# A layer norm moved beside the ternary products, and mixing inputs projected two blocks ahead

### Which function is being tuned?

```python
x = x + ffn(_layernorm(x), W1, b1, W2, b2)      # ternary: gelu(h @ t(W1) + b1) @ t(W2) + b2
xp = _layernorm(x)                              # the layer's input
x = x + mixing(xp)

def mixing(x, ...):                             # all three steps see the same x
    normed = layernorm(x, ln1_g, ln1_b)         # a norm of the norm
    r = normed @ Wr + br
    alpha = sigmoid(r[..., 0:1])
    halt = sigmoid(r[..., 1:2] + step_bias[step])            # step = 0, 1, 2
    xs, z = split(normed @ Win_ssm)
    ssm_out = (silu(conv4(xs) + cb) * sigmoid(z)) @ Wout_ssm
    attn_out = attention(normed) @ Wout * sigmoid(normed @ Wgate)
    blended = ls1 * ((1 - alpha) * ssm_out + alpha * attn_out)
    ...                                         # experts, then a sum over the steps, weighted by halt
```

### What does the change do?

`phase_twice_normed` is removed. A new class `TwiceNorm` is given to `phase_ffn` as its norm: it takes one set of statistics a block, works out the root of the variance and the product of both norms' factors on GpSimd, and writes the rows normalised once (`once`, added to `X`) and twice (`xn`, transposed into `XT`). On VectorE the order in each turn is: normalise the block two back, add the product of the block one back, take that block's statistics. The constants of the attention are made in the same stage. `phase_mix_inputs` is rewritten: TensorE projects two blocks ahead, buffers of the convolution and the gates are doubled, the router's weights are widened to five columns ahead of the loop, ScalarE scales the output product, GpSimd scales the attention gate, and the halting weights are worked out once at the end. The removed lines of the mixing stage stand in the kernel above.

```diff
...
 class Norm:
+    lag = ()
@@ -297,6 +298,74 @@
         ins.then_inc(self.e["logits_read"].sem, 1)
+class TwiceNorm(Norm):
+    lag = (1, 1, 2)
+    def __init__(self, k, bank, scale, shift, once):
+        super().__init__(k, 4, bank, scale=scale, shift=shift)
+        self.once = once
+        self.mv2, self.vare2, self.rstd2, self.twice, self.var2 = k.carve((2, 4, 2), (2, 4), (2, 4), (2, 4), (4,),
+                                                                          base=k.scr[:, 4000:4100])
+    def stats(self, dve, it):
+        k, mv = self.k, self.mv2[:, it % 2, :, :]
+        for j in range(4):
+            dve.bn_stats(k.stats[:, j, :], self.rows(it, j))
+        dve.drain()
+        for j in range(4):
+            dve.bn_aggr(mv[:, j, :], k.stats[:, j, :])
+        dve.drain()
+        dve.tensor_scalar_add(self.vare2[:, it % 2, :], mv[:, :, 1], LN_EPS).then_inc(self.e["var_ready"].sem, 1)
+    def pool_rstd(self, pool, it):
+        pool.wait_ge(self.e["var_ready"].sem, self.e["var_ready"].at(it))
+        half, rstd = self.k.neghalf[:, 0:4], self.rstd2[:, it % 2, :]
+        pool.tensor_tensor(rstd, self.vare2[:, it % 2, :], half, ALU.pow)
+        pool.drain()
+        pool.tensor_tensor(self.var2, self.mv2[:, it % 2, :, 1], rstd, ALU.mult)
+        pool.drain()
+        pool.tensor_tensor(self.var2, self.var2, rstd, ALU.mult)
+        pool.drain()
+        pool.tensor_scalar(self.var2, self.var2, LN_EPS, None, ALU.add)
+        pool.drain()
+        pool.tensor_tensor(self.var2, self.var2, half, ALU.pow)
+        pool.drain()
+        pool.tensor_tensor(self.twice[:, it % 2, :], self.var2, rstd, ALU.mult).then_inc(self.e["rstd_ready"].sem, 1)
+    def normalise(self, dve, it):
+        k, h = self.k, it % 2
+        dve.wait_ge(self.e["rstd_ready"].sem, self.e["rstd_ready"].at(it))
+        if it:
+            dve.wait_ge(self.e["turned"].sem, self.e["turned"].at(it - 1))
+        for j in range(4):
+            ins = dve.tensor_scalar(k.xn[:, j, :], self.rows(it, j), self.mv2[:, h, j, 0:1], self.twice[:, h, j:j + 1],
+                                    ALU.subtract, ALU.mult)
+        ins.then_inc(self.e["xn_ready"].sem, 1)
+        for j in range(4):
+            dve.tensor_scalar(self.once[:, it * 4 + j, :], self.rows(it, j), self.mv2[:, h, j, 0:1],
+                              self.rstd2[:, h, j:j + 1], ALU.subtract, ALU.mult)
+        dve.drain()
+        xb = k.X[:, 4 * it:4 * it + 4, :]
+        dve.tensor_tensor(xb, xb, self.once[:, 4 * it:4 * it + 4, :], ALU.add)
+        dve.drain()
+def staged_by(lag, order, eng, n, body, late):
+    for it in range(n + max(lag)):
+        def stages(it=it):
+            for s in order:
+                if 0 <= it - lag[s] < n:
+                    late(it - lag[s], s)
+        if it < n:
+            body(it, stages)
+        else:
+            stages()
...
+    lag = ln.lag if ln else ()
...
+        if lag:
+
+            staged_by((2,), (0,), pe, NBLK, lambda it, stages: body(it, lambda s: stages() if s == 0 else None), late)
+        else:
+            over_staged(pe, NBLK, body, late, 2)
 
...
+        if lag:
+            staged_by((2,), (0,), act, NBLK, lambda it, stages: body(it, lambda s: stages() if s == 0 else None), late)
+        else:
+            over_staged(act, NBLK, body, late, 2)
 
...
-        over_staged(dve, NBLK, body, late, 3)
+        if lag:
+            staged_by(lag, (2, 0, 1), dve, NBLK, lambda it, stages: stages(), late)
+        else:
+            over_staged(dve, NBLK, body, late, 3)
 
     def pool(pool):
         if ln:
-            over(pool, NBLK, lambda it: ln.pool(pool, it))
+            if lag:
+                for it in range(NBLK):
+                    ln.pool(pool, it)
+            else:
+                over(pool, NBLK, lambda it: ln.pool(pool, it))
         if consts:
             consts.pool(pool)
...
-def phase_mix_inputs(k, xp, ssm, gate, wsum, rest):
+def phase_mix_inputs(k, ssm, gate, wsum):
...
-    e = k.signals(NBLK, xs_ready=1, xz_ready=1, nat_in=1, z_gate=1, g_gate=1, r_biased=1, r_kept=1,
-                  conv_ready=1, conv_gate=1, ssm_in=1, ssm_out=1, ssm_read=1, gg_used=1)
-    xs, c, sg, zg, u, gg, r, al, hl, tm = k.carve(
-        (512,), (512,), (512,), (512,), (512,), (4, 128), (4, 4), (4, 1), (3, 4), (4, 4))
+    e = k.signals(NBLK, xz_ready=1, nat_in=1, z_gate=1, g_gate=1, r_biased=1, r_kept=1, conv_ready=1, conv_gate=1, ssm_in=1,
+                  ssm_out=1, ssm_read=1, gg_used=1)
+    c, sg, zg, u, gg, share, wr, br, hl = k.carve(
+        (2, 512), (512,), (2, 512), (2, 512), (4, 128), (32, 5), (5,), (5,), (3, 32))
+    router_set = k.sem("router_set")
...
+    def pe(pe):
+        pe.wait_ge(router_set, 1)
+        def project(it):
+            wait(pe, "conv_ready", it - 1)
+            pe.matmul(ps[:, 0, :], w["win"][:, 0:P], k.XT[:, cols(it)], start=True, stop=True)
+            wait(pe, "z_gate", it - 1)
+            pe.matmul(ps[:, 1, :], w["win"][:, P:2 * P], k.XT[:, cols(it)], start=True,
+                      stop=True).then_inc(e["xz_ready"].sem, 1)
+        def natural(it):
+            wait(pe, "g_gate", it - 1)
+            wait(pe, "r_biased", it - 1)
+            for j in range(4):
+                x = k.XT[:, BLK * it + j * P:BLK * it + j * P + P]
+                pe.matmul(ps[:, 2, j * P:(j + 1) * P], x, w["wgate"], start=True, stop=True)
+                ins = pe.matmul(ps[:, 3, 5 * j:5 * j + 5], x, wr, start=True, stop=True)
+            ins.then_inc(e["nat_in"].sem, 1)
+        def mix(it):
+            wait(pe, "ssm_in", it)
+            wait(pe, "ssm_read", it - 1)
+            for j in range(4):
+                ins = pe.matmul(ps[:, 4, j * P:(j + 1) * P], u[:, it % 2, j * P:(j + 1) * P], w["wssm"], start=True, stop=True)
+            ins.then_inc(e["ssm_out"].sem, 1)
+        for it in range(-2, NBLK):
+            if there(it + 2):
+                project(it + 2)
+                natural(it + 2)
+            if there(it):
+                mix(it)
+    def act(act):
+        def gates(it):
+            wait(act, "xz_ready", it)
+            wait(act, "ssm_in", it - 2)
+            act.activation(zg[:, it % 2, :], ps[:, 1, :], ACT.Sigmoid).then_inc(e["z_gate"].sem, 1)
+            wait(act, "nat_in", it)
+            wait(act, "gg_used", it - 1)
+            act.activation(gg, tiles4(ps[:, 2, :]), ACT.Sigmoid).then_inc(e["g_gate"].sem, 1)
+            wait(act, "r_biased", it)
+            act.activation(share[:, tl(it), :], share[:, tl(it), :], ACT.Sigmoid).then_inc(e["r_kept"].sem, 1)
+        def conv_gate(it):
+            wait(act, "conv_ready", it)
+            wait(act, "ssm_in", it - 1)
+            act.activation(sg, c[:, it % 2, :], ACT.Sigmoid).then_inc(e["conv_gate"].sem, 1)
+        def keep(it):
+            wait(act, "ssm_out", it)
+            for j in range(4):
+                t = 4 * it + j
+                ins = act.activation(ssm[:, t, :], ps[:, 4, j * P:(j + 1) * P], ACT.Identity, scale=share[:, t, 4:5])
+            ins.then_inc(e["ssm_read"].sem, 1)
+        for it in range(-1, NBLK):
+            if there(it + 1):
+                gates(it + 1)
+            if there(it + 1):
+                conv_gate(it + 1)
+            if there(it):
+                keep(it)
...
+        for it in range(NBLK):
+            wait(pool, "g_gate", it)
+            wait(pool, "r_kept", it)
+            pool.tensor_tensor(gate[:, tl(it), :], gg, share[:, tl(it), 0:1].broadcast_to([P, 4, P]),
+                               ALU.mult).then_inc(e["gg_used"].sem, 1)
+        dve.tensor_copy(wr[:, 0:1], w["wr"][:, 0:1])
+        dve.tensor_copy(wr[:, 1:4], w["wr"][:, 1:2].broadcast_to([P, 3]))
+        dve.tensor_scalar(wr[:, 4:5], w["wr"][:, 0:1], -1.0, None, ALU.mult)
+        dve.tensor_copy(br[:, 0:1], w["br"][:, 0:1])
+        dve.tensor_tensor(br[:, 1:4], w["br"][:, 1:2].broadcast_to([P, 3]), w["sb"], ALU.add)
+        dve.tensor_scalar(br[:, 4:5], w["br"][:, 0:1], -1.0, None, ALU.mult)
+        dve.drain().then_inc(router_set, 1)
+        def conv(it):
+            wait(dve, "xz_ready", it)
+            wait(dve, "ssm_in", it - 2)
+            dve.drain()
+            conv_taps(dve, two(c[:, it % 2, :]), two(ps[:, 0, :]), w["cw"], w["cb"])
+        def biased(it):
+            wait(dve, "nat_in", it)
+            dve.tensor_tensor(share[:, tl(it), :], ps[:, 3, 0:20].rearrange("p (j n) -> p j n", n=5), row4(br, 4),
+                              ALU.add).then_inc(e["r_biased"].sem, 1)
+        def gated(it):
+            wait(dve, "conv_gate", it)
+            dve.tensor_tensor(c[:, it % 2, :], c[:, it % 2, :], sg, ALU.mult)
+            dve.drain()
+            wait(dve, "z_gate", it)
+            wait(dve, "ssm_out", it - 2)
+            dve.tensor_tensor(u[:, it % 2, :], c[:, it % 2, :], zg[:, it % 2, :], ALU.mult).then_inc(e["ssm_in"].sem, 1)
+        for it in range(-1, NBLK):
+            if there(it + 1):
+                conv(it + 1)
```

(107 more changed lines are left out.)

### Where does the old version spend its time?

The page is one execution under the profiler, slowest core; times in us unless marked ns, Lnnn a source line. Parts: engine busy times, 40 slices in busy tenths (PEclk is TensorE's granted clock), DMA queues, the critical chain, the costliest instruction groups (busy, mean ns, idle before and its releaser), DMA issues. The chain is left out here.

```text
span 2248.1 us, 47845 instructions
## 1 busy us (share of the span) xinstructions
PE 1625.8 (72%) x16593; PEld 1155.2 (51%) x16593; DVE 1229.2 (55%) x3424; ACT 827.0 (37%) x1562; POOL 524.9 (23%) x718
## 2 busy tenths in 40 slices
PE   2877999996189968799967164888878388331982
PEld 1644666664044436588745043545545288221881
DVE  4654677775634347455532666677775343543334
ACT  1422455654011115344322021555554277100661
POOL 3111011111000004433100210122332255355551
PEclk9988899998599979899969566798897599555996
DMA  3000222220099990000010000222220222211224
GB/s 154 1 2 9 64 57 57 56 58 11 0 168 164 165 122 1 2 3 3 3 57 2 0 0 21 63 62 62 65 69 28 86 76 75 72 51 38 73 76 129
DMA packets 146576, 123.83 MB, mean 55 GB/s; under 512 B 16865, under 2 KB 135521, under 8 KB 145601
## 3 DMA queue, kind: packets, MB, share of 16 engines
q1 hardware_dynamic: 137728, 103.30, 22.6%
q0 software_dynamic: 8640, 17.78, 2.4%
HBM read 32.73 MB, written 54.60 MB: 39 GB/s over the span
## 5 line engine op out<-in xcount | busy, mean ns | idle before, releaser
L1312 DVE TENSOR_REDUCE small<-ps 128x8 f32<-128x1024 f32 (+1 forms) x256 | 310.5, 1222 | 128.5 <-PE ps L1082 73.3
L1226 ACT ACTIVATE scr<-ps 128x1024 f32<-128x1024 f32 x256 | 262.2, 1024 | 253.0 <-PE ps L1057 121.6
L239 POOL TENSOR_TENSOR rstd<-vare,neghalf 128x4 f32<-128x4 f32 (+1 forms) x88 | 79.4, 902 | 685.9 <-DVE vare L218 685.8
L1095 PE MATMUL ps<-scr 128*32 128x256 f32 x2048 | 176.0, 419 | 0.2 <-ACT scr L1226 0.2
L2559 POOL DMA_INDIRECT results<-scr x142 | 136.2, 959 | 152.1 <-DVE scr L2550 66.4
L1044 PE MATMUL ps<-scr_r 32*128 32x256 f32 x1024 | 138.3, 349 | 43.6 <-issue 24.5
L1044 PEld LDWEIGHTS ps<-scr_r 32*128 32x128 f32 x1024 | 83.9, 199 | 164.5 <-issue 94.7
L2489 PE MATMUL ps<-scr 128*128 128x128 f32 x1136 | 155.1, 281 | 2.5 <-ACT scr L2516 2.1
L1075 PE MATMUL ps<-scr_r 32*128 32x256 f32 x1024 | 140.3, 357 | 20.5 <-DMA scr_r<-scr_r 17.0
L2541 DVE TENSOR_TENSOR scr<-ps,scr 128x256 f32<-128x256 f32 x142 | 60.3, 425 | 157.5 <-ACT scr L2531 127.7
L2489 PEld LDWEIGHTS ps<-scr 128*128 128x128 f32 x1136 | 142.1, 196 | 4.4 <-issue 4.0
(11 more groups left out here) (391 smaller groups left out, 3601.5 us busy)
## 6 DMA issues: line engine op xcount, KB each, us to landing
scr_r<-scr_r SPq DMA_DIRECT2D x512, 64.0 KB
rows_m<-logits SPq DMA_DIRECT2D x8, 2064.0 KB, 33.8
rows_f<-logits SPq DMA_DIRECT2D x8, 2064.0 KB, 33.5
scr<-results SPq DMA_DIRECT2D x32, 256.0 KB
scr<-rows_m SPq DMA_DIRECT2D x71, 64.5 KB
scr<-rows_f SPq DMA_DIRECT2D x71, 64.5 KB
region<-in_l3f SPq DMA_DIRECT2D x1, 3076.0 KB, 9.9
scr<-in_l3m SPq DMA_DIRECT2D x1, 3072.0 KB, 9.7
```

Source lines behind the costliest of these rows:

```text
L239: pool.tensor_tensor(k.rstd[:, 0:self.J], k.vare[:, 0:self.J], k.neghalf[:, 0:self.J], ALU.pow).then_inc(self.e["rstd_ready"].sem, 1)
L1095: ins = pe.matmul(ps[32 * r:32 * r + 32, 6, col:col + 256], Vp[:, c % 2, 4 * kt + r, at:at + 32], PT[:, g % 2, r, kt * 256:kt * 256 + 256] ...
L1226: act.activation(PT[:, g % 2, 2 * x:2 * x + 2, :], ps[:, 4:6, :], ACT.Exp).then_inc(e["prob_ready"].sem, 1)
L1312: dve.tensor_reduce(nf[:, half, 0:blocks, at:at + 2].rearrange("p q a -> p a q"), ps[:, 2 * (p % 2):2 * (p % 2) + 2, :].rearrange("p a (q ...
```

### How long did it take before?

| what | value |
|---|---|
| time, median of 3 runs | 2252.25 us (2247.8 to 2253.64) |
| the profiled execution's own time, and its span | 2249.95 us, 2248.1 us |
| busy share: TensorE, VectorE, ScalarE, GpSimd | 72%, 55%, 37%, 23% |
| mean granted clock of TensorE | 0.839 |

### What was predicted before the run?

VectorE waiting for GpSimd's root was taken to bound products with norm, VectorE's taps plus gating or projection the mixing. Savings of 41 us (135.4 to 94) and 32 (91.8 to 60) gave 2,180 us, range 2,162 to 2,200.

### Did it help?

Faster: a run takes 3.4% less time than it did.

The changed kernel takes 2173.68 us, the median of 8 runs (2169.32 to 2179.34), where the kernel before takes 2252.48 us beside it. The ratio is 0.966, with a 95% interval of 0.9642 to 0.9677: about 79 us are gone. The profiled execution took 2173.96 us with a span of 2172.2 us, and TensorE's mean granted clock is 0.853.

What follows compares the result with a forecast made beforehand.

Steps and rivals of the forecast that it cites:

- The stages and what fills them: Stages before the third attention: TensorE busy 61.47 us in products, 8.86 in the norm; no engine full in mixing.
- the shorter trip: Norm of the norm: a single GpSimd trip with two powers replaces two trips; no separate saving given.
- a serial loop of 10.1 us: Products with norm, per block: adds 1.6, statistics 1.6, GpSimd 3.8, normalisations and add 3.1, against 8.0 for products alone.
- the eight rounds: Products with norm: eight blocks of the loop take 82 us.
- Filling and emptying: Products with norm: about 12 us on top of the eight blocks, making 94 us.
- The mixing stage: Mixing inputs before the third attention: 60 us expected in place of 91.8, 32 saved.
- The round: Mixing stage, per block: VectorE's taps 3.4 plus gating 2.0 or next projection 1.9, about 5.8 us.
- Set-up, slow start and tail: Mixing stage: slower start, router set-up and tail included in the expected 60 us, without a size of their own.
- projecting ahead: Mixing stage: removes TensorE's 3.42 us idle before its projections, leaving about 5.8 us a block.
- The sum: Both changed stages together: 41 us saved in products and norm, 32 in mixing.
- The way to a slower kernel: Products stage: waits of some 2 us a block drop TensorE to its low clock in both stages; slower, chance 0.02.
- The 15 us a block: Products stage under the slower case: products take about 15 us a block at TensorE's low clock, mixing 10.

### Why was the prediction right, and which terms were mis-sized?

The main cause is overlap in two places. The norm of the norm, which had been a serial stage of 71.1 us with TensorE busy for 8.86 of them, now runs under the ternary products: products and norm fall from 135.4 to 91.5 us. And the mixing stage, in which projection, taps and gating of a block followed each other, falls from 91.8 to 54.4 us, chiefly because TensorE projects the next block while VectorE gates the one before: with the steps of a block put back one after the other on all engines, the stage took 83.3 us. The kernel falls from 2252.48 to 2173.68 us, ratio 0.966 (0.9642 to 0.9677).

- **The stages and what fills them.** The prediction read from the stage windows that the norm leaves TensorE idle and that no engine is full in the mixing stage. The trace agrees, and the parts add up: with the norm's half alone the kernel takes 2.0% less (ratio 0.9799, 0.9762 to 0.9835), with the new norm kept as a stage of its own, which leaves the mixing half, 1.4% less (0.9857, 0.9819 to 0.9896), and with both 3.4%. The Trainium skill says, on the page "Perfetto Trace Analysis" under "Optimization Strategy", that a kernel whose busiest engine changes over time may gain by interleaving those regimes. This case's trace agrees: a stage with TensorE busy 61.47 of 64.3 us and one with VectorE busy 47.42 of 71.1 us take 91.5 us together.
- **One GpSimd trip in place of two saves nothing by itself.** The prediction named the shorter trip beside the move, without a price of its own. With the new norm after the products, products and norm took 134.3 us, and a block's round in the norm 8.27 us against 8.45 before.
- **The norm is not hidden wholly; a serial loop of 10.1 us sets the products' pace.** VectorE waits for GpSimd's root before it may add the next block's product. This was the step that mattered, as TensorE alone needs 8.0 us a block. Measured: adds 1.66, statistics 1.66, GpSimd 3.65, normalisations and add 2.98, together 9.95 us. With the add and the statistics put ahead of the normalisation, and nothing else changed, the round fell to 7.85 us, the stage to 76.5 and the kernel to a ratio of 0.9569. The stage was predicted at 94 us and took 91.5: the eight rounds were put at 82 us, though 8 x 10.1 is 80.8, and took 79.6 (8 x 9.95). Filling and emptying were put at 12 us and took 11.9; no row stood behind the 12, so that it fits so closely is luck.
- **The mixing stage was the larger miss: 60 us predicted, 54.4 measured.** The round was put at about 5.8 us, taps (3.4) plus the longer of gating (2.0) and next projection (1.9); these make 5.4, so 0.4 us had no term. It is 5.53, and it is the projection that is longer: 2.13 us from its start to the taps' start, against 1.51 for the gating, after which VectorE waits 0.48 us. Set-up, slow start and tail were put at 13.6 us (60 - 8 x 5.8) and took 10.2 (54.4 - 8 x 5.53), the larger part of the miss. The prediction named projecting ahead as the source of the gain. With TensorE's projections and the steps of VectorE and ScalarE put back into one block after the other, 28.9 of the 37.4 us were lost again; the other 8.5 are left to the new division of work and the doubled buffers, which no run takes apart. And the gain is not overlap alone: in that run rounds took 10.39 us with the projections at the low clock and 8.59 in the one round with them at the high clock, against 5.53.
- **The sum.** 73 us were forecast as saved in these stages, 81.3 were. The rest of the program, whose code is the same, was 5.4 us longer in this profiled run (2026.3 against 2020.9), and no run here says why; the runs of the changed kernel alone spread over 10 us. By the medians the saving is 78.8.
- **The way to a slower kernel** that was named, TensorE falling to its low clock through the waits of the products stage, happened in part and cost nothing in the steady rounds. The windows of three rounds in the changed kernel (bounds, length, busy time of PE, PEld, DVE, ACT and POOL, PEclk, transfers):

```profile
1184.80:1194.70 9.90, 9.49 (x44) 6.63 (x44) 5.63 (x20) 3.21 (x5) 2.88 (x6) 0.83 0.00 1
1194.70:1204.70 10.00, 7.83 (x44) 5.55 (x45) 5.64 (x20) 3.85 (x6) 2.88 (x6) 1.00 0.00 0
1204.70:1214.60 9.90, 9.50 (x44) 6.60 (x44) 5.64 (x20) 3.20 (x5) 2.88 (x6) 0.83 0.01 2
```

Every other round has part of its products at the low clock (0.83), and TensorE is busy 9.49 us in it instead of 7.83. Yet these rounds all last the same 9.95 us, because VectorE and GpSimd set the pace: the slower products only fill TensorE's wait, which is 0.46 us at the end of such a round and 2.12 at the end of the other. The 15 us a block that the prediction held possible would have needed the low clock all through every round (an estimate: twice the 7.83 us), and the mixing stage's steady rounds kept a granted clock of 1.00. The 2,260 us named for this way does not follow from the prediction's own terms either: 8 x 15 + 12 and 8 x 10 + 13.6 make 225.6 us, against 227.2 before, so the kernel would have ended at about 2,251.

### What carries over to other kernels?

When a stage is moved beside another, follow the order of each engine's own work round the loop: a step that waits for a slow answer from another engine should not stand ahead of a step whose input is ready. Here the add and the statistics put ahead of the normalisation were worth 2.1 us a block (9.95 to 7.85). And price a stage by its round, start to start, rather than by the busy time of its engines: the new norm has 10.6 us less VectorE work and, when it stands alone, takes 69.5 us where the old one took 71.1.

### What did the runs show of the hardware?

In the steady rounds of the products stage TensorE's clock fell only after the longer waits. After waits of 2.67 and 2.12 us the next eight products took 2.02 and 1.50 us instead of 1.13; after another of 2.12 us they took 1.13, and the two products behind them 1.69 instead of 1.02. In the rounds with a wait of 0.46 us, and in the mixing stage's steady rounds with waits of 0.83 us, the granted clock was 1.00. But a long wait did not always bring a fall: in the mixing stage with its steps put back one after the other, a wait of 3.09 us was followed by projections of 1.13 and 1.02 us, at a granted clock of 1.00. What decides is open here.

VectorE took longer beside some of GpSimd's large operations. In the changed kernel the gating multiply that ran beside GpSimd's multiply took 1.38 us instead of 0.69, and four normalisations beside GpSimd's clearing of two buffers (the first is shown) 2.40 instead of 1.11, of which one took 1.82:

```profile
1249.75 1.38 POOL L966 MEMSET scr<- 128x1536 f32 x1
1249.86 2.40 DVE L344 TENSOR_SCALAR xn<-X,scr 128x128 f32<-128x128 f32 x4 [3.72 <-POOL scr L336]
...
1268.43 1.11 POOL L2311 TENSOR_TENSOR region<-scr 128x512 f32<-128x512 f32 x1 [4.40 <-ACT scr L2285]
1268.70 1.38 DVE L2341 TENSOR_TENSOR scr<-scr 128x512 f32<-128x512 f32 x1
```

The Trainium skill, on the page "GPSIMD Engine Reference" under "1. Specifications", says that GpSimd shares its SBUF interfaces with VectorE, with contention for VectorE's instructions with two SBUF inputs or in a 2-port mode. The multiply has two SBUF inputs, and its 1.38 us against 0.69 agree. In the steady rounds GpSimd's multiply starts as the gating ends (1291.78 in the trace), the gating takes its 0.69 us, and the tap beside it, from 1292.34, keeps its 0.81 us.

On GpSimd the power on 128x4 values takes 1.01 to 1.04 us in the changed kernel, a multiply of the same shape 0.20. With the add ahead of the normalisation, where GpSimd works beside VectorE's normalisations and their add, the two powers of the round shown took 1.07 and 1.25 us.
